# A transformer block on eight cores: negated mean on Pool, tile order at two places, and new places for the slices of the output projection

## The chip, the cores and the metric

The kernel runs on all 8 cores of one Trainium2 chip; each core computes one of eight samples and shares nothing with the others but the chip. The metric is the device time of the slowest core, in microseconds. Engines: PE (TensorE, matmul), ACT (ScalarE), DVE (VectorE), Pool (GpSimd), SP (SyncE, here only a queue of DMA issues). Each engine runs its own list of instructions in the order in which it was written; semaphores tie the lists together.

## The reference

For x of 2048 tokens by 2048 features per core, all weights shared:

```python
xn = layernorm(x)                       # no affine part
# attention branch: s
Xn = layernorm(xn) * gamma + beta       # a layernorm of a layernorm
Q, K, V = split(Xn @ W_in + b_in)
K, V = rotary(K), rotary(V)             # on the first 1024 columns
A = 0.5 * sum_over_tokens_free(cos_sim(K) * cos_sim(V)) + 0.5   # one number per feature
s = (A * Q) @ W_out + b_out + xn
# gated MLP on int weights: f
f = down(silu(gate(xn)) * up(xn))       # W = (wq - 128) * scale, hidden 5632
out = x + s * silu(f)
```

## The kernel before

The program is written by hand as five lists, one per engine. Order on an engine is the order of the code; DMA loads are issued by SP (x, biases, stores) and by Pool (all weights, with a cast to bf16 on the way). `t` counts tiles of 128 tokens times chunks of 512 columns.

**Stage 1, K and V (to 569 us).** For each of 16 token tiles `il`: SP loads `x_t[il % 3]` (1 MB); DVE takes `bn_stats` of four slices and aggregates them to mean and variance in `mvA` (`stats`); ACT makes the two reciprocal deviations `rstdA` and `rrA` (`rsq`); Pool writes (x - mean) * rr in bf16 to `xn2b` (`scale_x2`); PE transposes it 16 times (`transposes_x2`); ACT and DVE evict each half to `xn2T` with gamma and beta (`evac_x2`). PE multiplies each tile with a K chunk and a V chunk (16 matmuls of 512 columns each), DVE adds the biases (`kb`, `vb`), multiplies them (`pst`), SP stores the product. Four chunks `ci` are done; only during the first are x tiles loaded. In that chunk DVE's order in each step is `stats(il + 3)`, `kv(0, il)`, `evac_x2(il + 2)`, and SP's is `load_x(il + 3)`, the wait for the product `v_pq`, and its store. Pool issues the second pair of K and V weights behind `scale_x2(4)`.

**Stage 2, Q (569 to 820 us).** 16 blocks `m` of 64 matmuls with `wqB[m % 3]`, evicted by ACT to `qT`. Between blocks PE does `token_sum`, ten matmuls with one output row each, which reduce the stored products `p_t` (two buffers) over tokens. Behind the 16th sum DVE builds the row A (`v_a`), which goes through memory to `a_T` and scales the rows of `W_out` in `woB` (`scale_wo`).

**Stage 3, output projection (820 to 1116 us).** 4 chunks `j` of 512 output columns by 16 token tiles. For each `t`: SP loads `x_y` (256 KB), Pool writes the plain layernorm to `xs` (f32), ACT copies it to `xnb` (bf16), PE transposes it (4 times) for the MLP and multiplies 16 times with `woB`, DVE copies the transposes to `xnT`, adds the bias `boB` and then the PSUM tile to `xs`, SP stores it. SP's order per step is `load_xy(t + 2)`, then the wait for `v_s` of tile t, then the store. All of `x_y`, `xs`, `xnb` have three, three and two buffers. Pool issues the weights `woB` of chunk 2 and 3 at t = 16 and 32, ahead of that tile's layernorm, behind a wait for `t_y`.

**Stages 4 and 5, MLP (from 1116 us).** 44 blocks of gate and up projections, then the down projection in 64 tiles. The change does not touch them.

The buffers of the stages share memory: stage 3's small buffers lie where stage 2 has `wqB[0]` to `wqB[2]` (12 KB a partition, at the region's start) and then `p_t[0]` and `p_t[1]` (5 KB each).

Of the kernel before, what the change touches and what calls it, by code (L numbers as in the profile page):

```python
# [6 lines left out]
F32 = mybir.dt.float32  # L7
# [3 lines left out]
ALU = mybir.AluOpType  # L11
# [3 lines left out]
D = 2048  # L15
# [3 lines left out]
NT = S // 128  # L19
# [8 lines left out]
def build_program():  # L28
# [40 lines left out]
    idtb = G.al("idtb", [128, 128], BF16)  # L69
    cst = G.al("cst_sb", [128, NC_CST], F32)  # L70
    mvA = G.al("mvA", [128, NT, 2], F32)
    rstdA = G.al("rstdA", [128, NT], F32)
    rrA = G.al("rrA", [128, NT], F32)
    lnS = G.al("lnS", [128, 4], F32)
# [50 lines left out]


    xnT = Region(A0, 64 * KB).al("xnT", [128, NKT, S], BF16)
    RC = Region(C0, 24 * KB)
    x_y = [RC.al(f"x_y{i}", [128, 512], F32) for i in range(3)]
    xs = [RC.al(f"xs{i}", [128, 512], F32) for i in range(3)]  # L130
    xnb = [RC.al(f"xnb{i}", [128, 512], BF16) for i in range(2)]
    boB = RC.al("boB", [128, D], F32)
    RD = Region(D0, LIMIT - D0)
    woB = [RD.al(f"woB{i}", [128, NKT, 512], BF16) for i in range(2)]
    wgB, wuB = [], []
# [25 lines left out]
    def sem(name):  # L161
        return nc.alloc_semaphore(name)
# [10 lines left out]
    d_p = [sem("d_p0"), sem("d_p1")]  # L173
    d_as, d_aT = sem("d_as"), sem("d_aT")
    d_wo = [sem("d_wo0"), sem("d_wo1")]
    d_bo = sem("d_bo")
    d_xy = [sem(f"d_xy{i}") for i in range(3)]
    d_ss = [sem(f"d_ss{i}") for i in range(3)]
    d_wf = [sem("d_wf0"), sem("d_wf1")]
# [24 lines left out]
    def row(ap):  # L204
        return ap.rearrange("(o d) -> o d", o=1)

    def prog_sync(e):
# [15 lines left out]
            e.dma_start(rop[n % 2], rope[CHUNKS[2 + n // 16], n % 16]).then_inc(d_rop[n % 2], 16)  # L223

        load_x(0)
        e.dma_start(cst, cst_in).then_inc(d_cst, 16)
        load_x(1)
        load_bias(0)
        load_x(2)
        for ci in range(4):  # L230
            for il in range(NT):
                t = ci * 16 + il
# [37 lines left out]
            e.dma_start(x_y[t % 3], x_in[il * 128:(il + 1) * 128,  # L270
                                         j * 512:(j + 1) * 512]).then_inc(d_xy[t % 3], 16)

        e.wait_ge(t_q, 64)
        e.dma_start(boB, row(b_out).broadcast_to([128, D])).then_inc(d_bo, 16)
        load_xy(0)
        load_xy(1)
        for t in range(64):
            if t + 2 < 64:
                load_xy(t + 2)
            e.wait_ge(v_s, t + 1)  # L280
            e.dma_start(s_scr[t // 16, t % 16], xs[t % 3]).then_inc(d_ss[t % 3], 16)

# [49 lines left out]
    def prog_gpsimd(e):  # L332
        def scale_x2(il):
            e.wait_ge(d_x[il % 3], 16 * (il // 3 + 1))
            e.wait_ge(a_rr, il + 1)
            if il >= 2:
                e.wait_ge(t_tp, 2 * (il - 1))
            e.tensor_scalar(xn2b[il % 2], x_t[il % 3], mvA[:, il, 0:1], rrA[:, il:il + 1],  # L338
                            ALU.subtract, ALU.mult).then_inc(g_x2, 1)

        e.dma_start(idtb, ident_in).then_inc(d_id, 16)
        c0 = CHUNKS[0]
# [49 lines left out]
        for t in range(64):  # L392
            if t in (16, 32):
                load_wo(t // 16 + 1)
            il = t % 16
            e.wait_ge(d_xy[t % 3], 16 * (t // 3 + 1))
            if t >= 3:
                e.wait_ge(d_ss[t % 3], 16 * (t // 3))
            e.tensor_scalar(xs[t % 3], x_y[t % 3], mvA[:, il, 0:1], rstdA[:, il:il + 1],  # L399
                            ALU.subtract, ALU.mult).then_inc(g_xs, 1)  # L400

        def load_wd(q, s):
            e.dma_start(wdB[q % 2][:, s * SEG:(s + 1) * SEG, :],
# [19 lines left out]
    def prog_vector(e):  # L423
# [7 lines left out]
        def stats(il):  # L431
            st = bnst[il % 2]
            e.wait_ge(d_x[il % 3], 16 * (il // 3 + 1))
            for c in range(4):
                e.bn_stats(st[:, c * 6:(c + 1) * 6],  # L435
                           x_t[il % 3][:, c * 512:(c + 1) * 512]).then_inc(v_bn, 1)
            e.wait_ge(v_bn, 4 * il + 4)
            e.bn_aggr(mvA[:, il, :], st).then_inc(v_mv, 1)

        def evac_x2(il):  # L440
            src = psb[5 + 2 * (il % 2)]
# [100 lines left out]
        for j in range(4):  # L542
            for il in range(NT):
                t = j * 16 + il
                e.wait_ge(t_xt, t + 1)
                e.tensor_copy(xnT[:, 4 * j:4 * j + 4, il * 128:(il + 1) * 128],
                              psb[4 + t % 4][:, 0:512].rearrange("p (q t) -> p q t", q=4)
                              ).then_inc(v_xt, 1)
                e.wait_ge(g_xs, t + 1)
                e.wait_ge(a_xb, t + 1)  # L550
                if t == 0:
                    e.wait_ge(d_bo, 16)
                own(e.tensor_tensor(xs[t % 3], xs[t % 3], boB[:, j * 512:(j + 1) * 512], ALU.add))
                e.wait_ge(t_y, t + 1)
                e.tensor_tensor(xs[t % 3], xs[t % 3], ps[t % 4], ALU.add).then_inc(v_s, 1)
                if il >= 8 and j < 3:
                    if il == 8:
                        e.wait_ge(d_wo[(j + 1) % 2], 16 * ((j + 1) // 2 + 1))
                    scale_wo(j + 1, 2 * (il - 8))
                    scale_wo(j + 1, 2 * (il - 8) + 1)  # L560
                if t == 60:
                    sub_wf(0)
# [134 lines left out]
    def prog_tensor(e):  # L697
# [13 lines left out]
                ins.then_inc(t_tp, 1)  # L711

        transposes_x2(0)
        transposes_x2(1)
        for ci in range(4):
            slot = ci % 2
            if ci >= 1:
                e.wait_ge(d_w[slot], 32 * ((ci + 1) // 2))
            for il in range(NT):
                t = ci * 16 + il  # L720
                if ci == 0:
                    e.wait_ge(a_x2, il + 1)
                    e.wait_ge(v_x2, il + 1)
                if t >= 2:
                    e.wait_ge(v_k, t - 1)
                for k in range(NKT):
                    if t == 0 and k % 4 == 0:
                        e.wait_ge(d_wk0[k // 4], 16)
                    ins = e.matmul(ps[(2 * t) % 4], xn2T[:, k, il * 128:(il + 1) * 128],  # L729
                                   wkB[slot][:, k, :], start=(k == 0), stop=(k == NKT - 1))  # L730
                ins.then_inc(t_k, 1)
                if t >= 2:
                    e.wait_ge(v_v, t - 1)
                for k in range(NKT):
                    if t == 0 and k % 4 == 0:
                        e.wait_ge(d_wv0[k // 4], 16)
                    ins = e.matmul(ps[(2 * t + 1) % 4], xn2T[:, k, il * 128:(il + 1) * 128],  # L737
                                   wvB[slot][:, k, :], start=(k == 0), stop=(k == NKT - 1))
                ins.then_inc(t_v, 1)
                if ci == 0 and il + 2 < NT:  # L740
                    transposes_x2(il + 2)
# [14 lines left out]
        for m in range(NKT):  # L756
            e.wait_ge(d_wq[m % 3], 16 * (m // 3 + 1))
            for n in range(4):
# [10 lines left out]
                    ins = e.matmul(ps[g % 3], wqB[m % 3][:, k, :], xn2T[:, k, n * 512:(n + 1) * 512],  # L769
                                   start=(k == 0), stop=(k == NKT - 1))  # L770
                ins.then_inc(t_q, 1)
            if 2 <= m < 10:
                token_sum(2 * (m - 2))
                token_sum(2 * (m - 2) + 1)

        e.wait_ge(v_a, 1)
        for j in range(4):
            for il in range(NT):
                t = j * 16 + il
                e.wait_ge(a_xb, t + 1)  # L780
                if t >= 4:
                    e.wait_ge(v_xt, t - 3)
                for q in range(4):
                    ins = e.transpose(psb[4 + t % 4][:, q * 128:(q + 1) * 128],
                                      xnb[t % 2][:, q * 128:(q + 1) * 128], idtb)
                ins.then_inc(t_xt, 1)
                if il == 0:
                    e.wait_ge(v_wo, j + 1)
                if t == 0:
# [3 lines left out]
                for k in range(NKT):  # L793
                    ins = e.matmul(ps[t % 4], qT[:, k, il * 128:(il + 1) * 128],  # L794
                                   woB[j % 2][:, k, :], start=(k == 0), stop=(k == NKT - 1))
                ins.then_inc(t_y, 1)

        for m in range(NHT):
            e.wait_ge(v_wf, m + 1)
# [135 lines left out]
```

## Time and profile before

| what | us |
|---|---|
| the runs | 3023.78, 3397.63, 2999.17 (median 3023.78) |
| the profiled execution | 3000.21 |
| its slowest core (core 3), first to last instruction | 2998.5 |
| the other cores | 2970.1 to 2995.9 |
| PE busy on core 3 | 2801.2 (93%) |
| Pool busy | 346.9 (12%) |
| DVE busy | 784.0 (26%) |

All rows below are of core 3. Busy time is summed from first to last; what matters for an edit is which wait ends last where it acts.

### The profile page before, as it was taken

The page shows a single profiled execution, that of the slowest core. Times are in us where ns is not written, and L with a number is a line of the kernel's source. Part 1 is how long each engine was busy: PE and PEld are TensorE (multiplying, and loading weights), DVE is VectorE, ACT ScalarE, POOL GpSimd, SP SyncE. Part 2 cuts the span into 40 slices and gives each one's busy share as a digit, 9 for nine tenths or more (in the row PEclk, how much of TensorE's full clock was granted, in tenths as well). Part 3 has the DMA queues.
Part 4 walks back from the last instruction along what each step waited for, and adds up shares of the span by engine and source line. Part 5 has one row for each costly group of instructions (what it writes and reads, how often), then busy time and mean ns, then how long its engine had stood idle before and what let it go on. Part 6 is the DMA issues. An engine that isn't in the chain of part 4 may idle for free.

```text
span 2998.5 us, 33892 instructions; the slowest of 8 cores (2970.1 to 2998.5 us)
## 1 busy us (share of the span) xinstructions
PE 2801.2 (93%) x13136; PEld 1270.4 (42%) x13136; DVE 784.0 (26%) x1319; ACT 415.1 (14%) x852; POOL 346.9 (12%) x239
## 2 busy tenths in 40 slices
PE   5589999989988899999999999999999899958999
PEld 2234444434433344444444444444444344423444
DVE  4453366400044431111111111111111133312332
ACT  3242133211111111111110111110011000000000
POOL 6460000000054440000000000000000000000000
PEclk8799999999999999999999999999999999979999
DMA  7524532445144431222222122222241877785762
GB/s 163 132 85 83 97 92 66 99 111 125 41 118 134 141 109 38 50 53 48 42 51 53 38 51 53 48 42 51 53 76 37 162 169 172 168 205 175 163 157 71
DMA packets 109504, 286.49 MB, mean 96 GB/s; under 512 B 14113, under 2 KB 37793, under 8 KB 100769
## 3 DMA queue, kind: packets, MB, share of 16 engines
q0 software_dynamic: 22320, 125.87, 24.0%
q1 hardware_dynamic: 87026, 158.46, 16.8%
q8 instruction: 106, 1.74, 0.2%
q14 instruction: 52, 0.43, 0.0%
HBM read 354.56 MB, written 55.58 MB: 137 GB/s over the span
## 4 chain that ended last, share of the span: by engine, by line
PE 72%; DMA 20%; DVE 3%; POOL 2%; SPq 2%; issue 1%; ACT 0%; DVEq 0%; ACTq 0%; POOLq 0%
PE ps L815 20%; PE ps L810 20%; DMA out<-s_f 10%; PE ps L826 9%; PE ps L769 7%; PE ps L737 5%; PE ps L729 5%; PE ps L794 3%; DMA x_t<-x 3%; DMA x_y<-x 3%; POOL xs L399 1%; DVE bnst L435 1%; DMA rop<-rope 1%; DMA wvB<-wv 1%; DMA p_t<-p_scr 1%
## 5 line engine op out<-in xcount | busy, mean ns | idle before, releaser
L826 PE MATMUL ps<-wdB,hT 128*128 128x512 bf16 x2816 | 614.4, 381 | 48.8 <-DMA hT<-h_scr 40.4
L815 PE MATMUL ps<-xnT,wuB 128*128 128x512 bf16 x2816 | 636.5, 379 | 0.0
L810 PE MATMUL ps<-xnT,wgB 128*128 128x512 bf16 x2816 | 636.5, 379 | 0.0
L826 PEld LDWEIGHTS ps<-wdB,hT 128*128 128x128 bf16 x2816 | 276.7, 98 | 386.3 <-issue 58.5
L810 PEld LDWEIGHTS ps<-xnT,wgB 128*128 128x128 bf16 x2816 | 275.6, 98 | 332.2
L815 PEld LDWEIGHTS ps<-xnT,wuB 128*128 128x128 bf16 x2816 | 275.5, 98 | 332.3
L692 ACT ACTIVATE sig<-ps,cst_sb 128x512 f32<-128x512 f32 x176 | 120.9, 687 | 1097.1 <-PE ps L810 1097.1
L729 PE MATMUL ps<-wkB,xn2T 128*128 128x512 bf16 x1024 | 242.0, 391 | 7.8 <-DVE kb L460 7.7
L794 PE MATMUL ps<-woB,qT 128*128 128x512 bf16 x1024 | 239.7, 389 | 1.4 <-DVE woB L526 1.4
L737 PE MATMUL ps<-wvB,xn2T 128*128 128x512 bf16 x1024 | 234.5, 382 | 6.5 <-DMA wvB<-wv 6.5
L769 PE MATMUL ps<-xn2T,wqB 128*128 128x512 bf16 x1024 | 224.4, 381 | 0.0
L581 DVE SCALAR_TENSOR_TENSOR hT<-ps,cst_sb,sig 128x512 bf16<-128x512 f32 x88 | 66.1, 751 | 536.6 <-PE ps L815 536.6
L581 DVE SCALAR_TENSOR_TENSOR hst<-ps,cst_sb,sig 128x512 bf16<-128x512 f32 x88 | 66.1, 751 | 492.2 <-PE ps L815 492.2
L399 POOL TENSOR_SCALAR xs<-x_y,mvA,rstdA 128x512 f32<-128x512 f32 x64 | 140.9, 2202 | 176.0 <-DMA x_y<-x 175.9
L729 PEld LDWEIGHTS ps<-wkB,xn2T 128*128 128x128 bf16 x1024 | 102.2, 101 | 133.7 <-issue 22.9
L737 PEld LDWEIGHTS ps<-wvB,xn2T 128*128 128x128 bf16 x1024 | 100.2, 98 | 130.0 <-issue 10.8
L367 POOL DMA_DIRECT2D wgB<-wg x44 | 23.3, 530 | 1122.2 <-PE ps L815 1122.2
L769 PEld LDWEIGHTS ps<-xn2T,wqB 128*128 128x128 bf16 x1024 | 100.1, 98 | 124.1 <-issue 6.4
L794 PEld LDWEIGHTS ps<-woB,qT 128*128 128x128 bf16 x1024 | 99.8, 100 | 113.4 <-issue 12.2
L338 POOL TENSOR_SCALAR xn2b<-x_t,mvA,rrA 128x2048 bf16<-128x2048 f32 x16 | 121.8, 7613 | 80.3 <-ACT rrA L628 80.3
L695 ACT ACTIVATE fst<-fst 128x512 f32<-128x512 f32 x64 | 40.3, 629 | 627.0 <-DVE fst L597 627.0
L597 DVE TENSOR_TENSOR fst<-ps,sdB 128x512 f32<-128x512 f32 x64 | 44.1, 689 | 267.7 <-PE ps L826 267.7
(68 smaller groups left out, 1088.9 us busy)
## 6 DMA issues: line engine op xcount, KB each, us to landing
wdB<-wd POOLq DMA_DIRECT2D x32, 1408.0 KB, 28.4
wgB<-wg POOLq DMA_DIRECT2D x44, 512.0 KB, 5.7
wuB<-wu POOLq DMA_DIRECT2D x44, 512.0 KB, 7.8
x_t<-x SPq DMA_DIRECT2D x16, 1024.0 KB, 5.6
x_y<-x SPq DMA_DIRECT2D x64, 256.0 KB, 3.3
s_scr<-xs SPq DMA_DIRECT2D x64, 256.0 KB, 2.3
s_f<-s_scr SPq DMA_DIRECT2D x64, 256.0 KB, 2.9
x_f<-x SPq DMA_DIRECT2D x64, 256.0 KB, 3.8
```

The lines of the kernel that those rows point to most:

```text
L338: e.tensor_scalar(xn2b[il % 2], x_t[il % 3], mvA[:, il, 0:1], rrA[:, il:il + 1], ALU.subtract, ALU.mult).then_inc(g_x2, 1)
L399: e.tensor_scalar(xs[t % 3], x_y[t % 3], mvA[:, il, 0:1], rstdA[:, il:il + 1], ALU.subtract, ALU.mult).then_inc(g_xs, 1)
L581: e.scalar_tensor_tensor(dst, ps[(2 * g + 1) % 8], suP[:, m:m + 1], sig[g % 2], ALU.mult, ALU.mult).then_inc(v_h, 1)
L597: e.tensor_tensor(fst[t % 2], ps[t % 8], sdB[q % 2], ALU.mult).then_inc(v_fd, 1)
L692: e.activation(sig[g % 2], ps[(2 * g) % 8], AF.Silu, scale=sgP[:, m:m + 1]).then_inc(a_g, 1)
L729: ins = e.matmul(ps[(2 * t) % 4], xn2T[:, k, il * 128:(il + 1) * 128], wkB[slot][:, k, :], start=(k == 0), stop=(k == NKT - 1))
L737: ins = e.matmul(ps[(2 * t + 1) % 4], xn2T[:, k, il * 128:(il + 1) * 128], wvB[slot][:, k, :], start=(k == 0), stop=(k == NKT - 1))
L769: ins = e.matmul(ps[g % 3], wqB[m % 3][:, k, :], xn2T[:, k, n * 512:(n + 1) * 512], start=(k == 0), stop=(k == NKT - 1))
L794: ins = e.matmul(ps[t % 4], qT[:, k, il * 128:(il + 1) * 128], woB[j % 2][:, k, :], start=(k == 0), stop=(k == NKT - 1))
L810: ins = e.matmul(ps[(2 * g) % 8], wgB[m % 2][:, k, :], xnT[:, k, n * 512:(n + 1) * 512], start=(k == 0), stop=(k == NKT - 1))
L815: ins = e.matmul(ps[(2 * g + 1) % 8], wuB[m % 2][:, k, :], xnT[:, k, n * 512:(n + 1) * 512], start=(k == 0), stop=(k == NKT - 1))
L826: ins = e.matmul(ps[t % 8], hT[il // 4][:, k, (il % 4) * 128:(il % 4 + 1) * 128], wdB[q % 2][:, k, :], start=(k == 0), stop=(k == NHT - 1))
```

## The change

Five edits. (1) DVE writes the negated mean to a new tile `nmA`, behind a wait for its own aggregate, and both layernorms of Pool add it instead of subtracting the mean. (2) The first K tile stands ahead of the second set of transposes, and SP loads x tile 1 ahead of the constants and x tile 2 ahead of the first bias. (3) Token sums start one Q block later. (4) In stage 3 the buffers are laid out anew: `xs` and `xnb` lie on `wqB[1]` and `wqB[2]`, `x_y` and the bias on `p_t`; so SP loads x and bias without the wait for the last Q group, and Pool starts when PE has done 60 of 64 groups. The bias comes in four slices of 512 columns in two buffers. (5) At tile 0 of stage 3 the matmuls stand ahead of the transposes.

```diff
@@ buffers of stage 3
-    RC = Region(C0, 24 * KB)
-    x_y = [RC.al(f"x_y{i}", [128, 512], F32) for i in range(3)]
+    RC = Region(C0 + 4 * KB, 20 * KB)
     xs = [RC.al(f"xs{i}", [128, 512], F32) for i in range(3)]
     xnb = [RC.al(f"xnb{i}", [128, 512], BF16) for i in range(2)]
-    boB = RC.al("boB", [128, D], F32)
+    x_y = [RC.al(f"x_y{i}", [128, 512], F32) for i in range(3)]
+    boB = [RC.al(f"boB{i}", [128, 512], F32) for i in range(2)]
@@ SP
         load_x(0)
+        load_x(1)
         e.dma_start(cst, cst_in).then_inc(d_cst, 16)
-        load_x(1)
+        load_x(2)
         load_bias(0)
-        load_x(2)
...
-        e.wait_ge(t_q, 64)
-        e.dma_start(boB, row(b_out).broadcast_to([128, D])).then_inc(d_bo, 16)
+        def load_bo(j):
+            if j >= 2:
+                e.wait_ge(v_s, 16 * (j - 1))
+            e.dma_start(boB[j % 2], row(b_out[j * 512:(j + 1) * 512])
+                        .broadcast_to([128, 512])).then_inc(d_bo[j % 2], 16)
+
+        load_bo(0)
         load_xy(0)
         load_xy(1)
         for t in range(64):
             if t + 2 < 64:
                 load_xy(t + 2)
+            if t % 16 == 2 and t < 48:
+                load_bo(t // 16 + 1)
@@ Pool
-            e.tensor_scalar(xn2b[il % 2], x_t[il % 3], mvA[:, il, 0:1], rrA[:, il:il + 1],
-                            ALU.subtract, ALU.mult).then_inc(g_x2, 1)
+            e.tensor_scalar(xn2b[il % 2], x_t[il % 3], nmA[:, il:il + 1], rrA[:, il:il + 1],
+                            ALU.add, ALU.mult).then_inc(g_x2, 1)
...
+            if t == 0:
+                e.wait_ge(t_q, 60)
+                for i in (1, 2):
+                    e.wait_ge(d_wq[i], 16 * 5)
...
-            e.tensor_scalar(xs[t % 3], x_y[t % 3], mvA[:, il, 0:1], rstdA[:, il:il + 1],
-                            ALU.subtract, ALU.mult).then_inc(g_xs, 1)
+            e.tensor_scalar(xs[t % 3], x_y[t % 3], nmA[:, il:il + 1], rstdA[:, il:il + 1],
+                            ALU.add, ALU.mult).then_inc(g_xs, 1)
@@ DVE
-            e.bn_aggr(mvA[:, il, :], st).then_inc(v_mv, 1)
+            own(e.bn_aggr(mvA[:, il, :], st))
+            e.tensor_scalar(nmA[:, il:il + 1], mvA[:, il, 0:1], -1.0, None,
+                            ALU.mult).then_inc(v_mv, 1)
@@ PE
         transposes_x2(0)
-        transposes_x2(1)
...
+                if t == 0:
+                    transposes_x2(1)
...
-            if 2 <= m < 10:
-                token_sum(2 * (m - 2))
-                token_sum(2 * (m - 2) + 1)
+            if 3 <= m < 11:
+                token_sum(2 * (m - 3))
+                token_sum(2 * (m - 3) + 1)
```

What stands on PE in a row at the start of stage 1, before (`xn2b` are the scaled tiles, `wkB` and `wvB` the K and V weights):

```order
L709 MATMUL ps<-idtb,xn2b_68 128x128 x16
L709 MATMUL ps<-idtb,xn2b_69 128x128 x16
L729 MATMUL ps<-wkB_61,xn2T 128x512 x16
L737 MATMUL ps<-wvB_63,xn2T 128x512 x16
L709 MATMUL ps<-idtb,xn2b_68 128x128 x16
```

and after:

```order
L723 MATMUL ps<-idtb,xn2b_69 128x128 x16
L742 MATMUL ps<-wkB_62,xn2T 128x512 x16
L723 MATMUL ps<-idtb,xn2b_70 128x128 x16
L752 MATMUL ps<-wvB_64,xn2T 128x512 x16
L723 MATMUL ps<-idtb,xn2b_69 128x128 x16
```

The first K group has moved ahead of the transposes of tile 1, which now stand between K and V of tile 0.

On PE at the start of stage 3, before (`wqB` are Q's weights, `xnb` the bf16 layernorm, `woB` the output weights):

```order
L769 MATMUL ps<-xn2T,wqB_88 128x512 x64
L784 MATMUL ps<-idtb,xnb_102 128x128 x4
L794 MATMUL ps<-woB_105,qT 128x512 x16
L784 MATMUL ps<-idtb,xnb_103 128x128 x4
L794 MATMUL ps<-woB_105,qT 128x512 x16
```

and after:

```order
L784 MATMUL ps<-xn2T,wqB_89 128x512 x64
L813 MATMUL ps<-woB_107,qT 128x512 x16
L796 MATMUL ps<-idtb,xnb_100 128x128 x4
L796 MATMUL ps<-idtb,xnb_101 128x128 x4
L813 MATMUL ps<-woB_107,qT 128x512 x16
```

Behind the last Q block there now stand the 16 matmuls of tile 0, which read no layernorm, and both first transposes come behind them.

On SP at the same place, before:

```order
L263 DMA a_T<-a_scr 128x16x1 [waits d_as]
L274 DMA boB<-b_out 128x2048 [waits t_q]
L270 DMA x_y_96<-x 128x512
L270 DMA x_y_97<-x 128x512
L270 DMA x_y_98<-x 128x512
L281 DMA s_scr<-xs_99 128x512 [waits v_s]
```

and after:

```order
L264 DMA a_T<-a_scr 128x16x1 [waits d_as]
L277 DMA boB_105<-b_out 128x512
L271 DMA x_y_102<-x 128x512
L271 DMA x_y_103<-x 128x512
L271 DMA x_y_104<-x 128x512
L289 DMA s_scr<-xs_97 128x512 [waits v_s]
```

The wait for the Q groups (`t_q`) is gone from the bias load, so nothing stands between `a_T` and the first three x loads.

## Rows read from the trace of the kernel before

**Rows 1.** The page's first line: span of the slowest core.

```profile
span 2998.5 us, 33892 instructions; the slowest of 8 cores (2970.1 to 2998.5 us)
```

**Rows 2.** PE's waits to 1120 us: who for whom, total us, times, longest.

```profile
PE ps L709 <- POOL xn2b L338: 74.4, 14, 25.3
PE ps L784 <- ACT xnb L686: 43.6, 25, 8.9
PE ps L751 <- DMA p_t<-p_scr: 8.7, 2, 5.2
```

**Rows 3.** Timeline, one round of stage 1: start, duration, engine, line, operation, [idle].

```profile
181.78 0.67 SPq L212 DMA_DIRECT2D x_t<-x  x1
...
187.24 2.47 DVE L435 BATCH_NORM_STATS2 bnst<-x_t 128x6 f32<-128x512 f32 x4 [3.99 <-DMA x_t<-x]
...
189.81 0.26 DVE L438 BATCH_NORM_AGGREGATE mvA<-bnst 128x2 f32<-128x24 f32 x1
189.99 0.68 DVE L460 TENSOR_TENSOR kb<-ps,bkB 128x512 f32<-128x512 f32 x1
...
191.45 0.69 DVE L470 TENSOR_TENSOR pst<-kb,vb 128x512 bf16<-128x512 f32 x1 [0.17 <-DVE vb L464]
...
192.72 0.33 SPq L212 DMA_DIRECT2D x_t<-x  x1
```

**Rows 4.** Timeline, start of stage 3.

```profile
819.33 0.69 ACT L680 ACTIVATE qT<-ps,cst_sb 128x512 bf16<-128x512 f32 x1 [2.77 <-PE ps L769]
...
828.51 5.00 PE L794 MATMUL ps<-woB,qT 128*128 128x512 bf16 x16
...
833.57 3.62 PE L794 MATMUL ps<-woB,qT 128*128 128x512 bf16 x16
...
834.80 0.38 SPq L270 DMA_DIRECT2D x_y<-x  x1
...
838.07 2.07 POOL L399 TENSOR_SCALAR xs<-x_y,mvA,rstdA 128x512 f32<-128x512 f32 x1 [6.28 <-DMA x_y<-x]
...
841.06 0.38 PE L784 MATMUL ps<-idtb,xnb 128*128 128x128 bf16 x4 [0.20 <-ACT xnb L686]
```

**Rows 5.** PE's timeline late in stage 3: two waits, three tiles apart.

```profile
1066.06 0.38 PE L784 MATMUL ps<-idtb,xnb 128*128 128x128 bf16 x4 [0.65 <-ACT xnb L686]
...
1078.28 0.38 PE L784 MATMUL ps<-idtb,xnb 128*128 128x128 bf16 x4 [1.03 <-ACT xnb L686]
```

**Rows 6.** The instructions of tile `xs`, then `xn2b`: durations in ns, minimum, median, maximum.

```profile
L399 POOL TENSOR_SCALAR xs<-x_y,mvA,rstdA x64: 2062/2073/2644, 825.2 to 1106.2; 128x512 f32<-128x512 f32 x64
...
L338 POOL TENSOR_SCALAR xn2b<-x_t,mvA,rrA x16: 7227/7756/7759, 10.8 to 202.0; 128x2048 bf16<-128x2048 f32 x16
```

**Rows 7.** PE's timeline behind the two loads of `woB`: its four long waits.

```profile
898.18 0.59 PE L784 MATMUL ps<-idtb,xnb 128*128 128x128 bf16 x4 [4.33 <-ACT xnb L686]
...
913.81 0.58 PE L784 MATMUL ps<-idtb,xnb 128*128 128x128 bf16 x4 [5.77 <-ACT xnb L686]
...
976.70 0.58 PE L784 MATMUL ps<-idtb,xnb 128*128 128x128 bf16 x4 [4.33 <-ACT xnb L686]
...
992.20 0.58 PE L784 MATMUL ps<-idtb,xnb 128*128 128x128 bf16 x4 [5.64 <-ACT xnb L686]
```

**Rows 8.** PE's last transposes of stage 1.

```profile
210.19 1.05 PE L709 MATMUL ps<-idtb,xn2b 128*128 128x128 bf16 x16 [0.96 <-POOL xn2b L338]
```

**Rows 9.** The chain that ended last, loads of x tiles 6 and 7; Pool's timeline.

```profile
62.04 5.66 DMA x_t<-x
73.18 27.81 DMA x_t<-x
...
68.47 0.60 POOL L350 DMA_DIRECT2D wkB<-wk  x1
```

**Rows 10.** Timeline, first K group and the last quarter of the first V group.

```profile
29.23 5.55 PE L729 MATMUL ps<-wkB,xn2T 128*128 128x512 bf16 x16
...
46.02 1.86 PE L737 MATMUL ps<-wvB,xn2T 128*128 128x512 bf16 x4 [0.59 <-DMA wvB<-wv]
```

**Rows 11.** Timeline of stage 2: load of `woB`, a token sum, scaling of `woB`.

```profile
625.21 0.54 POOL L373 DMA_DIRECT2D woB<-wo  x1
...
645.51 2.29 PE L751 MATMUL ps<-p_t,wvec 128*1 128x512 bf16 x5 [5.20 <-DMA p_t<-p_scr]
...
748.39 4.29 DVE L526 TENSOR_SCALAR woB<-woB,a_T 128x512 bf16<-128x512 bf16 x16 [7.18 <-DMA a_T<-a_scr]
```

## What I expect of the change, and why

> **What bounds the kernel now.** I read the page's first lines and the execution's own time first: the slowest core spans 2998.5 us [rows 1], the execution took 3000.21 us, so 1.7 us lie around the span. The table of PE's waits up to 1120 us comes second. It shows where the change can act: 74.4 us on Pool's `xn2b`, 43.6 us on ACT's `xnb` (which waits for Pool's `xs` in turn) and 8.7 us on `p_t` [rows 2]. After 1120 us nothing is edited, and I carry 1880 us over as they are. Third comes the timeline of one round of each loop, since a wait on Pool does not say that Pool sets the pace.
>
> In stage 1 it does not. One round runs from the issue of an `x_t` load at 181.78 to the next at 192.72, 10.94 us. In between lie the transfer, `bn_stats` from 187.24, the aggregate at 189.81, the `kb`, `vb` and `pst` operations of an older tile to 192.1, and SP's store, behind which the next load stands in SP's queue [rows 3]. No Pool operation is in that ring. PE waits for Pool there, but Pool waits for x, and x for the ring. In the output projection Pool is in the ring: the load of tile t+2 goes out once tile t-1 is finished (834.80), Pool starts at 838.07, ACT follows, and PE transposes at 841.06 with 0.20 us of wait [rows 4]. Meanwhile PE has only three tiles of work: two of its waits lie 12.22 us apart (1066.06, 1078.28), and 1.03 us of that is wait, so its work is 11.19 us, 3.7 a tile [rows 5]. So PE loses about 1 us in three tiles, and only a shorter load, Pool or ACT step removes it.
>
> **The change, part by part.** (a) *Start of the output projection.* Before, x is loaded behind the last Q group; ACT ends that group's eviction at 819.33 + 0.69 = 820.02, yet the first output matmul starts at 828.51, runs 5.00 us where the next tile's take 3.62, and the fourth transposes stand at 841.06 [rows 4]. After, x and bias slices are loaded behind `v_a`, 60 us earlier (see f), and Pool works under the last `wq` block (64 matmuls, 14 us at 3.62 for 16); the matmuls of tile 0 need only ACT's last eviction: start 820.1, end 823.6. Its transposes end at 823.8. DVE's copy and two adds (at most 0.68 each, and 0.17 for its own wait [rows 3]) end about 826.0, and behind SP's store the next load goes out at 826.5 instead of 834.80. Adding the old 6.26 us from load to transposes (841.06 - 834.80) gives 832.8 instead of 841.06: **-8.3 us**. PE is ready then at 831.2, so 1.4 us of that is again wait. The wait of Pool for `t_q` 60 has nothing behind it but the remaining `xs`, since all `wq` loads are queued ahead of it.
>
> (b) *The negated mean on DVE.* It is inside stage 1's ring. Today `kb` starts 0.18 us after the aggregate starts, overlapped with it (189.81, 189.99). Now the aggregate must end (0.26), the engine's own wait adds 0.17 as before `pst` [rows 3], and the one-column operation takes at least its issue, which I put at 0.15 from that same 0.18 spacing: 0.58 - 0.18 = 0.4 us a round. Of 12 rounds (`x_t` loads 4 to 15) about ten are not swallowed by the weight burst described under (d): **+4 us**. Ends: 0.2 and 0.7 us a round, +2 to +8.
>
> (c) *Add and multiply instead of subtract and multiply on Pool.* The trace has no Pool add. The present form takes 2.07 us for 512 columns and 7.76 for 2048 [rows 6]; the difference is 3.7 ns a column, far above DVE's 0.68 us for an operation of 512 columns [rows 3]. The lower end is DVE's 0.68 us (a saving of 1.39), the upper end no saving at all; a loss is priced among the rivals. That Pool's price is 3 times DVE's for the same width and not for its start (the 2048 form costs 3.7 times the 512 one) says the loop per element is slow, and that is the part another pair of operations can change. I take a saving of 1.2 us, near the fast end: from there on the ring (12.2 - 1.2 = 11.0) is no longer than PE's 11.2, and the sum hardly depends on it.
> The Trainium skill (GPSIMD Engine Reference, Engine selection) has one-input work on Pool at roughly line rate; the trace disagrees by several times for subtract and multiply, which would fit a form off the fast path, and by that rule the saving would be at the fast end.
> Terms with 1.2 us (and 7.76 x 1.2/2.07 = 4.5 us for 2048 columns): the small waits of the projection are 43.6 - 8.9 at its start - 20.1 in the four long ones (4.33, 5.77, 4.33, 5.64, behind the two loads of `woB`) = 14.6 us in the other 20 places [rows 2, 7]; all but about half a microsecond go, **-14**. The wait left under (a) goes too, **-1.2**. Each of the two weight bursts holds two long waits; the second ends with an x load that lands at a time of its own (behind `woB`) plus Pool plus ACT, so each burst gives back one Pool saving, **-2.4**. In stage 1 the last scaled tile holds up PE's last transposes at 210.19 by 0.96, and the wait for Pool before every earlier tile pushed PE to that point [rows 2, 8], so a Pool op that is 4.5 shorter moves the end of the stage by **-4.5**.
>
> (d) *The second pair of K and V weights.* Pool issues it at 68.47, behind `scale_x2(4)`; x tile 7, issued behind that at 73.18, takes 27.81 us instead of the 5.66 of tile 6 [rows 9]. Bytes are the same; issued 4.5 us earlier, in a stretch with a single 1 MB load in flight, they end earlier: **-4.5**. Unchanged Pool: 0.
>
> (e) *K tile 0 ahead of the second transposes.* The K matmuls run from 29.23 to 34.8, right behind these transposes, and V waits for its weights until 46.02 in any case [rows 10]. K may start some us earlier; if its weights then hold it to the same end, the transposes, DVE's eviction, `bn_stats` of tile 3 and Pool's `scale_x2(3)` move back by up to 7 us. Cover: the 11 us from 34.8 to V's weights. Nothing gained or lost: **0**; were V's weights there at 35, it would cost up to 2 us. x tile 1 goes ahead of the constants on SP, one issue of 0.4 us, under the same cover: 0.
>
> (f) *Token sums one `wq` block later.* PE's 8.7 us on `p_t` come from one collision: the 4 MB of `woB` issued by Pool at 625.21 beside the two `p_t` loads that the sums just ended have freed; the next sums wait there, the first until 645.51 [rows 2, 11]. After the change, sums 0 and 1 end at that same time and free `p_t` for sums 2 and 3, needed at the same time: the same wait with other numbers, **0**; taken away it would be 8.7. `v_a` comes one block, 16 us, later; scaling `woB`, 4.29 us from 748.39 [rows 11], then ends by 770, well before 820.
>
> (g) *Bias in slices.* Three more issues on SP, each 0.38 us [rows 4], behind an x load and ahead of a wait for `v_s`: hidden. The slice at t = 18 adds 256 KB behind the 4 MB of `woB`; its cover is the wait for x there; uncovered 1 us. **0**.
>
> **Sum**: -8.3 + 4 - 14 - 1.2 - 2.4 - 4.5 - 4.5 = -31 us on 3000.2: **2969 us**. The runs shown are 2999.17 and 3023.78 beside it, and a median can lie some 0.5% above the profiled one; I write 2972.
>
> **Rivals.**
> - *Pool costs the same with add.* Then only (a) and (b) remain: -8.3 + 4 = -4, 2996 us. For it: nothing in the trace tells one arithmetic operation of Pool from another. Against it: the price per column above. 0.30.
> - *Pool gets halfway.* Saving 0.69 and 2.6 us: (a) -9.0, small waits -11 (each cut by 0.69 at most), bursts -1.4, stage 1 -2.6 -2.6, DVE +4: 2978 us. The Trainium skill (GPSIMD Engine Reference, Key points) calls VectorE about two times faster for elementwise work, which gives 1.4 us for the operation, this case. 0.16.
> - *The faster Pool brings the weight burst into x tile 6.* Its load goes out at 62.04 and takes 5.66 us [rows 9]; the weights' data start some 2 us behind their issue. With a saving beyond 3 us the burst overlaps the tail of that load. If x then is starved as tile 7 is now, tile 7 comes a whole transfer behind the burst: the 4.5 under (d) turns into +5, total 2979 us. It decides between savings of 3 and 5 us, just where I am. 0.15, taken out of the forecast's share.
> - *Slower: the new pair is the slow one on Pool.* From +0.2 us on an `xs` operation the gain of 4 is used up (20 rounds x 0.2). At double the price, 4.1 and 15.5 us, 20 rounds cost +41, bursts +4, and stage 1 gets Pool as its bound, 15.5 + 1 us against 10.94 in 12 rounds, +65: about 3100 us. Only the lack of any row for it speaks for it. 0.05.
> - *The change does not do what it says* (the first matmul still waits, for the copied `xs` or for `woB`): (a) is 0, 2977 with the fast Pool. 0.03.
>
> **How the numbers follow.** Forecast 0.31, burst rival 0.15, halfway 0.16, the same price 0.30, slower 0.05, no early start 0.03. The first three lie between 2965 and 2980. Low end: 2969 less 4 for the shortest Pool op and cheap DVE term, less 0.5% of scatter: 2948. High end: 2996 with +4 from (b)'s upper end and 0.7% of scatter: 3020. 2% of this time, 60 us, is about what a measurement of this kernel can tell from no change. No case but the slow Pool passes it on either side; a faster verdict needs twice the forecast gain: faster 0.05, same 0.90, slower 0.05.
>
> **What would show it.** In the changed profile: the mean of the `xs` operation (0.9 us by my value, 2.07 by the first rival) and of `xn2b` (3.3); the first output matmul at Q's end + 0.9 us and at full clock; PE's waits on `xnb` at some 17 us instead of 43.6; stage 1's round at 11.3 us; PE's waits on `p_t` still near 8.7, at the fourth and fifth `wq` block; the wait for x tile 7 shorter by 4, or tile 6 long. I am wrong if Pool's operation is unchanged or longer, or if the loads in the projection slow down as Pool speeds up.

## The result, and the profile after

Over 17 runs of each kernel on the same chips, the ratio of the changed kernel to the one before is **0.9919** (95% interval 0.9898 to 0.9941), 24 us of 3000 less (18 to 31). The sum of the forecast was 31 us less, and the time it put down 2972 us. The lowest times are 2975.17 and 2998.18. The median of all its runs, 3108.44 beside 3008.22, can't be used: in ten of the 17 the cores of one die or both ran at a lower granted clock (0.81 to 0.97 in place of 0.98), and the ratio leaves such runs out.

The page of the changed kernel, from its slowest core (core 5): the span, and busy time by engine.

```profile
span 2978.7 us, 33934 instructions; the slowest of 8 cores (2950.3 to 2978.7 us)
...
PE 2807.7 (94%) x13136; PEld 1269.3 (43%) x13136; DVE 800.1 (27%) x1335; ACT 414.5 (14%) x852; POOL 174.2 (6%) x239
```

Pool's busy time has halved, 346.9 to 174.2 us. The operations of Pool's two tiles, durations in ns as minimum, median, maximum, answer to [rows 6]:

```profile
L411 POOL TENSOR_SCALAR xs<-x_y,nmA,rstdA x64: 757/767/1756, 813.2 to 1091.2; 128x512 f32<-128x512 f32 x64
...
L346 POOL TENSOR_SCALAR xn2b<-x_t,nmA,rrA x16: 2039/2047/2552, 11.1 to 210.8; 128x2048 bf16<-128x2048 f32 x16
```

Add and multiply takes 0.77 us for 512 columns and 2.05 for 2048, where subtract and multiply took 2.07 and 7.76. PE's waits to 1120 us, who for whom, total, times, longest, answer to [rows 2]:

```profile
PE ps L723 <- POOL xn2b L346: 50.9, 10, 19.8
PE ps L796 <- ACT xnb L700: 22.9, 11, 7.7
PE ps L742 <- DVE xn2T L459: 10.3, 9, 1.4
PE ps L766 <- DMA p_t<-p_scr: 8.7, 2, 5.8
```

The waits on `xnb` fell from 43.6 to 22.9 us, those on `p_t` stayed at 8.7, as foreseen. The waits on Pool in stage 1 fell too, from 74.4 to 50.9, and yet stage 1 became longer. The reason is on DVE. One round of the ring in the timeline, to be held against [rows 3]:

```profile
176.38 0.33 SPq L213 DMA_DIRECT2D x_t<-x  x1
...
181.84 2.48 DVE L447 BATCH_NORM_STATS2 bnst<-x_t 128x6 f32<-128x512 f32 x4 [4.00 <-DMA x_t<-x]
184.42 0.26 DVE L450 BATCH_NORM_AGGREGATE mvA<-bnst 128x2 f32<-128x24 f32 x1
184.79 0.15 DVE L451 TENSOR_SCALAR nmA<-mvA 128x1 f32<-128x1 f32 x1
184.97 0.69 DVE L474 TENSOR_TENSOR kb<-ps,bkB 128x512 f32<-128x512 f32 x1
...
186.19 2.05 POOL L346 TENSOR_SCALAR xn2b<-x_t,nmA,rrA 128x2048 bf16<-128x2048 f32 x1 [10.91 <-ACT rrA L642]
...
186.43 2.35 DVE L484 TENSOR_TENSOR pst<-kb,vb 128x512 bf16<-128x512 f32 x1 [0.17 <-DVE vb L478]
...
189.33 0.33 SPq L213 DMA_DIRECT2D x_t<-x  x1
```

The round lasts 12.95 us (176.38 to 189.33) instead of 10.94. The negated mean and its wait account for 0.37: `kb` starts 0.55 us behind the aggregate's start, not 0.18. The rest is `pst`: 2.35 us instead of 0.69. It starts 0.24 us after Pool's layernorm and ends only when that has ended. A `pst` of more than 1 us is called held below. In the kernel before, Pool often started first too, by 0.12 us, and `pst` was not held:

```profile
105.17 7.75 POOL L338 TENSOR_SCALAR xn2b<-x_t,mvA,rrA 128x2048 bf16<-128x2048 f32 x1 [25.52 <-ACT rrA L628]
105.28 0.69 DVE L470 TENSOR_TENSOR pst<-kb,vb 128x512 bf16<-128x512 f32 x1 [0.17 <-DVE vb L464]
```

In the changed kernel each core has one round with a lead of 0.15 us beside eight with 0.23 or 0.24, and there `pst` is held as well:

```profile
68.04 2.04 POOL L346 TENSOR_SCALAR xn2b<-x_t,nmA,rrA 128x2048 bf16<-128x2048 f32 x1 [7.59 <-ACT rrA L642]
68.19 2.42 DVE L484 TENSOR_TENSOR pst<-kb,vb 128x512 bf16<-128x512 f32 x1
```

The following table gives, for the median of the eight cores, the time of the last transposes of stage 1, the first and the last Q matmul, the first output matmul and the first gate matmul (each the start of the first or last instruction of its line):

| kernel | last transposes | first Q | last Q | first output | first gate | held `pst` per core |
|---|---|---|---|---|---|---|
| before | 207.7 | 563.1 | 812.6 | 822.3 | 1109.6 | 0 |
| changed | 215.7 | 572.1 | 821.5 | 822.8 | 1089.6 | 9 |

By these medians stage 1 lost 8 us, the start of the projection gained 8.4 (9.7 to 1.3), the projection itself (first output to first gate) 20.5, the whole 20 at the first gate. A difference of two medians mixes cores, so for stage 3 I use the median of the eight cores' own stretches from last Q to first gate: 299.3 us before, 269.7 in the changed kernel. Behind the first gate nothing moved: gate and up take 1215.5 and 1215.6 us.

### The profile page after: what moved, and what is told of

It reads as the page before. It is cut to its first block, busy times and chain, and to the rows that moved or that the text cites. A ratio compares the mean times of both kernels' runs of the same rounds, so it can differ in the third digit from the quotient of the medians.

```text
span 2978.7 us, 33934 instructions; the slowest of 8 cores (2950.3 to 2978.7 us)
## 1 busy us (share of the span) xinstructions
PE 2807.7 (94%) x13136; PEld 1269.3 (43%) x13136; DVE 800.1 (27%) x1335; ACT 414.5 (14%) x852; POOL 174.2 (6%) x239
## 3 DMA queue, kind: packets, MB, share of 16 engines
q1 hardware_dynamic: 87458, 158.46, 16.7%
## 4 chain that ended last, share of the span: by engine, by line
PE 81%; DMA 13%; DVE 3%; issue 1%; SPq 1%; POOL 0%; ACT 0%; DVEq 0%; ACTq 0%; POOLq 0%
PE ps L836 20%; PE ps L831 20%; PE ps L847 16%; PE ps L784 7%; PE ps L813 6%; PE ps L742 5%; PE ps L752 5%; DMA out<-s_f 4%; DMA x_t<-x 3%; DMA x_y<-x 2%; DVE bnst L447 1%; DMA rop<-rope 1%; DMA wvB<-wv 1%; DMA wdB<-wd 1%; DMA p_t<-p_scr 1%
## 5 line engine op out<-in xcount | busy, mean ns | idle before, releaser
L742 PE MATMUL ps<-wkB,xn2T 128*128 128x512 bf16 x1024 | 250.2, 400 | 29.0 <-DVE xn2T L459 10.3
L614 DVE TENSOR_TENSOR s_f<-s_f,fst 128x512 f32<-128x512 f32 x64 | 44.3, 693 | 129.4 <-DMA s_f<-s_scr 88.0
L569 DVE TENSOR_TENSOR xs<-xs,ps 128x512 f32<-128x512 f32 x64 | 44.0, 688 | 124.5 <-PE ps L813 124.4
```

The costliest lines, as they stand in the source:

```text
L614: own(e.tensor_tensor(s_f[t % 3], s_f[t % 3], fst[t % 2], ALU.mult))
```

## The experiments

In the results below, "stage 1" is the time of the last transposes, median of the cores, as in the table, from one execution of each kernel. Each ratio is to the kernel before, run beside it on the same chip; the experiments ran on three different chips.

**Pool's layernorm behind DVE's product.**

```diff
             e.wait_ge(a_rr, il + 1)
+            if il >= 3:
+                e.wait_ge(v_pq, il - 2)
```

> The changed kernel, with one more wait on Pool: scale_x2(il) from tile 3 on waits until DVE has finished the K times V product pst of tile il-3, so that Pool's layernorm and DVE's pst no longer run at the same time. Theory 1 (in stage 1 the add form of Pool, once started, holds DVE's pst until it ends: 2.35 us instead of 0.69, and pst is in the ring that sets stage 1's pace): every pst takes 0.69 us, a round falls from 12.9 to about 11.3 us, the last transposes of stage 1 stand near 200 us instead of 213 to 219, and the whole is 12 to 16 us shorter than the changed kernel (ratio to the kernel before about 0.987 instead of 0.992), although Pool starts 0.7 us later in each round. Theory 2 (stage 1 is longer for the new DVE operation and its wait alone): rounds stay at 12.9 us and the ratio at 0.992 or above.

Measured: ratio 0.9884 (0.9856 to 0.9912), stage 1 at 208.4, no `pst` held. In its timeline `pst` comes first:

```profile
136.37 0.69 DVE L486 TENSOR_TENSOR pst<-kb,vb 128x512 bf16<-128x512 f32 x1 [0.17 <-DVE vb L480]
...
137.29 2.05 POOL L348 TENSOR_SCALAR xn2b<-x_t,nmA,rrA 128x2048 bf16<-128x2048 f32 x1 [8.96 <-DVE pst L486]
```

A wait *added* to Pool makes stage 1 7 us shorter, and its rounds last 11.2 us, as expected. By the ratio alone this kernel can't be told from the changed one, since the intervals overlap (0.9884, 0.9919). The time had been lost to the two running together, not to the negated mean alone. The gain was 7 us rather than 12 to 16. Part of the rest is that the loads moved with Pool: the second pair of weights is issued at 63.3 instead of 61.6, and the statistics of x tile 6 start at 98.0 instead of 95.9 (medians of the cores).

**Subtract and multiply in stage 1 only.**

```diff
-            e.tensor_scalar(xn2b[il % 2], x_t[il % 3], nmA[:, il:il + 1], rrA[:, il:il + 1],
-                            ALU.add, ALU.mult).then_inc(g_x2, 1)
+            e.tensor_scalar(xn2b[il % 2], x_t[il % 3], mvA[:, il, 0:1], rrA[:, il:il + 1],
+                            ALU.subtract, ALU.mult).then_inc(g_x2, 1)
```

> The changed kernel with Pool's old form, subtract and multiply by the mean itself, in stage 1 only; the negated mean is still computed and used in stage 3. Theory 1 (collision with the fast form): pst is back at 0.69 us, rounds at 10.94 + 0.37 = 11.3 us, last transposes near 211 us, so the slow Pool form makes the kernel faster than the changed one: ratio about 0.990. Theory 2 (the negated mean's operation and wait are the loss): rounds stay near 12.9 us and the slower Pool adds its 5.7 us twice, ratio about 0.995.

Measured: ratio 1.0000 (0.9987 to 1.0013), stage 1 at 244.1. Both theories fell. With the old form `pst` is held as well, and for longer:

```profile
140.09 7.24 POOL L346 TENSOR_SCALAR xn2b<-x_t,mvA,rrA 128x2048 bf16<-128x2048 f32 x1 [8.12 <-ACT rrA L642]
...
140.32 4.95 DVE L484 TENSOR_TENSOR pst<-kb,vb 128x512 bf16<-128x512 f32 x1 [0.17 <-DVE vb L478]
...
145.83 0.33 SPq L213 DMA_DIRECT2D x_t<-x  x1
```

Pool leads by 0.23 us, `pst` takes 4.95 us, and the next x load goes out late. So it is not the fast form that holds DVE. What the two kernels share and the kernel before lacks is the lead.

**Subtract and multiply in both stages** (the edit above in both places; the negated mean is computed and not used).

> The changed kernel with subtract and multiply on Pool in both stages; the negated mean is still computed, but nobody reads it. It tells the share of everything but the Pool form. By the sum of the prediction (early start of the projection -8.3, DVE operation +4, the rest 0): ratio 0.9985, first output matmul 1.3 us behind Q's end, PE's waits on xnb near 36 us. Rival (the early start gives nothing lasting, since the first x tiles are followed by the same ring): ratio 1.000 or above and waits on xnb near 44.

Measured: ratio 1.0091 (1.0055 to 1.0126), stage 1 at 243.4. The expectation of 0.9985 missed by 32 us, which is the same loss in stage 1 as in the run before: nine held `pst` a core at 4.26 us extra are 38 us. The early start is there (first output matmul 1.3 us behind the last Q instead of 9.8), but the projection behind it is longer, 292.7 against 289.5 us, and from last Q to first gate 5.3 us are left (294.0 against 299.3). PE's waits on `xnb`, expected near 36 us, are 43.9 in the median core against 45.9 before, as the rival had them; its "nothing lasting" did not hold.

**The new form alone, in the kernel before** (negated mean on DVE and add and multiply on Pool, no order and no buffer moved).

> The kernel before with the negated mean and Pool's add and multiply alone; no order and no buffer is moved. Theory 1: stage 1 loses (last transposes about 8 us later than before, pst at 2.35 us in most rounds), stage 3 gains 15 to 18 us (small waits gone, bursts shorter), together about -8 us, ratio 0.997. Rival (the gain in stage 3 needs the new buffers and the early start): stage 3 gains under 5 us and the ratio is 1.002 or above.

Measured: ratio 0.9964 (0.9938 to 0.9989). Stage 1 at 218.9, 11 us later than before, with 9 held `pst` a core; last Q to first gate takes 278.2 us instead of 299.3. The gain in stage 3 needs no new buffers, and the loss in stage 1 no new order. Of the two shares of stage 3, this run gives 21 us to the fast form, more than the 15 to 18 expected.

**Without the negated mean** (the changed kernel's order, buffers and early start, Pool's old form).

```diff
-            own(e.bn_aggr(mvA[:, il, :], st))
-            e.tensor_scalar(nmA[:, il:il + 1], mvA[:, il, 0:1], -1.0, None,
-                            ALU.mult).then_inc(v_mv, 1)
+            e.bn_aggr(mvA[:, il, :], st).then_inc(v_mv, 1)
```

> The changed kernel without its first edit altogether: no negated mean on DVE, subtract and multiply on Pool in both stages; order, buffers and early start stay. Theory 3 (the negated mean's operation lets Pool start 0.23 us ahead of DVE's pst where it had 0.12, and with that lead pst is held; the Pool form only sets how long): pst is 0.69 us again although Pool is as slow as in the last runs (where it was held for 4.95 us), the last transposes stand near 205 to 208 us instead of 243, and the ratio is 0.997, the early start alone. Theory 1 as first put (a matter of the fast form) has no account of the 4.95 us seen with the slow one. Rival (the new order of K tile and transposes or of the x loads caused the loss): last transposes stay near 240 us and the ratio near 1.009.

Measured: ratio 0.9959 (0.9926 to 0.9992), stage 1 at 208.8 instead of 243.4, no `pst` held but one of 1.11 us on one core. Pool still starts first, by 0.13 us:

```profile
127.85 7.76 POOL L345 TENSOR_SCALAR xn2b<-x_t,mvA,rrA 128x2048 bf16<-128x2048 f32 x1 [2.76 <-ACT rrA L639]
127.98 0.69 DVE L481 TENSOR_TENSOR pst<-kb,vb 128x512 bf16<-128x512 f32 x1 [0.17 <-DVE vb L475]
```

Between this kernel and the one of ratio 1.0091 lies only an operation of 0.15 us with its wait, and it costs 35 us. The third theory (the lead decides whether `pst` is held, the form only for how long) stands. The early start with the rest of the order is worth 12 us here by the ratio (2 to 22); from last Q to first gate it is 292.1 against 299.3.

**The negated mean on ACT.**

```diff
+            e.activation(nmA[:, il:il + 1], mvA[:, il, 0:1], AF.Copy, scale=-1.0)
             e.activation(rstdA[:, il:il + 1], ln_x, AF.Exp, scale=-0.5)
```

(and the aggregate as in the last diff)

> The changed kernel with the negated mean computed by ACT (a copy with scale -1 in its chain for the tile) instead of DVE; DVE's aggregate releases ACT as in the kernel before. Theory 3: DVE's order and times are those of before, Pool starts later by ACT's extra operation, 0.1 to 0.25 us, thus behind or with pst: no pst is held, a round is 10.9 to 11.0 us, and the ratio is about 0.984 to 0.986, a little better than with the wait on Pool (0.988). Rival (pst and the fast form collide whenever they overlap at all): pst at 2 us or more in most rounds, ratio 0.990 or above.

Measured: ratio 0.9858 (0.9807 to 0.9908), stage 1 at 201.6, no `pst` held.

```profile
135.69 0.26 DVE L450 BATCH_NORM_AGGREGATE mvA<-bnst 128x2 f32<-128x24 f32 x1
...
136.68 0.20 ACT L639 ACTIVATE nmA<-mvA 128x1 f32<-128x1 f32 x1
...
137.30 2.56 POOL L346 TENSOR_SCALAR xn2b<-x_t,nmA,rrA 128x2048 bf16<-128x2048 f32 x1 [8.48 <-ACT rrA L641]
137.33 0.69 DVE L482 TENSOR_TENSOR pst<-kb,vb 128x512 bf16<-128x512 f32 x1 [0.17 <-DVE vb L476]
```

ACT's operation takes 0.20 us and puts Pool's start 1.61 us behind the aggregate's; `pst` follows by 0.03. The two overlap fully, DVE loses nothing, and Pool's operation takes 2.56 us instead of 2.05, which nobody waits for. The rival (overlap as such is the cost) is out. Its interval overlaps that of the changed kernel at the edge; stage 1, 14 us shorter, tells the two apart. This is the change without its loss.

**The K and V tile ahead of the statistics.**

```diff
@@ DVE
-                if ci == 0 and il + 3 < NT:
-                    stats(il + 3)
                 kv(ci, il)
+                if ci == 0 and il + 3 < NT:
+                    stats(il + 3)
@@ ACT
-                if ci == 0 and il + 3 < NT:
-                    rsq(il + 3)
                 squares(ci, il)
                 if ci == 0 and il + 2 < NT:
                     evac_x2(il + 2)
+                if ci == 0 and il + 3 < NT:
+                    rsq(il + 3)
```

> The changed kernel with another order in stage 1: in each step DVE does the K and V tile il before the statistics of tile il+3 (before: behind them), and ACT its squares and eviction before the deviations of tile il+3. The ring load, statistics, kb, vb, pst, store, next load is cut, since pst no longer waits for an x load. If that ring sets the pace of stage 1, as the prediction had it: rounds of 9.5 to 10 us instead of 12.9, last transposes near 180 us instead of 216, ratio 0.978 to 0.982, and pst is not held since Pool works elsewhere in the round. Rival (PE, Pool and the evictions form a ring just as long): rounds stay above 11 us and the ratio at 0.988 or above.

Measured: ratio **0.9779** (0.9715 to 0.9843), stage 1 at 179.9, no `pst` held. Rows of one round, and the load two rounds on:

```profile
124.89 3.62 PE L742 MATMUL ps<-wkB,xn2T 128*128 128x512 bf16 x16
...
132.13 0.69 DVE L478 TENSOR_TENSOR vb<-ps,bkB 128x512 f32<-128x512 f32 x1 [1.61 <-PE ps L752]
...
132.69 3.62 PE L742 MATMUL ps<-wkB,xn2T 128*128 128x512 bf16 x16
...
133.00 0.69 DVE L484 TENSOR_TENSOR pst<-kb,vb 128x512 bf16<-128x512 f32 x1 [0.17 <-DVE vb L478]
...
133.61 2.46 DVE L447 BATCH_NORM_STATS2 bnst<-x_t 128x6 f32<-128x512 f32 x4
...
134.25 0.33 SPq L213 DMA_DIRECT2D x_t<-x  x1
...
136.65 2.11 DVE L459 TENSOR_SCALAR xn2T<-ps,cst_sb 128x128 bf16<-128x128 bf16 x8
...
150.95 0.33 SPq L213 DMA_DIRECT2D x_t<-x  x1
```

Behind `pst` the statistics of the next tile follow with no wait for x, and two rounds take 16.7 us, 8.35 each, less than the 9.5 to 10 expected. PE's own work for a tile, K group to K group without a wait (124.89 to 132.69), is 7.8, so little else is left in a round. The ring of loads that the prediction named as stage 1's bound was that bound. The ratio's interval is wide, and the 36 us that stage 1 lost (215.7 to 179.9) hold the end of the held `pst` too; the next run takes the two apart.

**Both together** (K and V first, negated mean on ACT).

> As the order with the K and V tile first, and the negated mean on ACT besides. DVE is shorter by 0.55 us a round; if the round is then set by DVE and the evictions it gains up to 6 us more, ratio 0.976 to 0.981; if PE or the loads set it, nothing.

Measured: ratio 0.9813 (0.9744 to 0.9882), stage 1 at 177.7. From the run before it can't be told apart (0.9779, intervals overlap); both beat the changed kernel. Where PE sets the round, 0.37 us of DVE are free. From the run with the mean on ACT it differs by the order alone, and neither has a held `pst`: stage 1 falls from 201.6 to 177.7, so the order is worth 24 us there, and the ratio goes from 0.9858 to 0.9813.

**Two single profiles for two terms of zero.** The token sums one block earlier again:

> The changed kernel with the token sums where they were, one Q block earlier. The prediction put their move at nothing, since the same weight load meets the two p_t loads that the block before has freed: PE's waits on p_t stay at 2 to 9 us depending on the core, and the Q stage's length (first to last Q matmul) at 248 us in the median core, as both kernels have it. Rival (the move took a collision away or brought one): the stage differs by 5 us or more.

Measured: the Q stage, first to last matmul, 248.9 us in the median core of the kernel before, 248.6 in the changed kernel and 248.6 here; PE's waits on `p_t` 6.1, 5.9 and 5.9 us. And the first transposes in their old order:

> The changed kernel with the transposes of tile 1 ahead of the first K tile again. The prediction put that order at nothing, under the cover of the wait for V's weights: the first V tile ends and x tile 4 is issued at 47 to 50 us as in the changed kernel. Rival (K first lets the start run ahead): the issue of x tile 4 comes 2 us or more later than in the changed kernel on most cores; other rival (it holds the start back): 2 us or more earlier.

Measured: x tile 4 is issued at 49.1 us here, 49.2 in the changed kernel and 49.3 in the kernel before, median of the cores; 9 `pst` a core held as in the changed kernel. Both moves are worth nothing that these profiles show.

## Why the prediction was right, and where it was wrong

The bound of stage 1, the bound of stage 3 and the size of the whole held; one term of stage 1 was missing, 10 to 15 us against a forecast of 31.

- **(a) Early start, -8.3.** Held in place and size: the first output matmul stands 1.3 us behind the last Q instead of 9.8, at full clock.

```profile
826.78 0.69 ACT L694 ACTIVATE qT<-ps,cst_sb 128x512 bf16<-128x512 f32 x1 [2.77 <-PE ps L784]
...
827.61 3.61 PE L813 MATMUL ps<-woB,qT 128*128 128x512 bf16 x16 [0.93 <-ACT qT L694]
...
833.93 0.38 SPq L271 DMA_DIRECT2D x_y<-x  x1
...
837.44 0.77 POOL L411 TENSOR_SCALAR xs<-x_y,nmA,rstdA 128x512 f32<-128x512 f32 x1 [21.94 <-DMA x_y<-x]
...
839.13 0.38 PE L796 MATMUL ps<-idtb,xnb 128*128 128x128 bf16 x4 [0.33 <-ACT xnb L700]
```

  What it keeps depends on the ring behind it. From last Q to first gate, the form being the old one, the two experiments give -5.3 and -7.2 us (one execution each), against the -8.3 of the sum. The load for tile 3 goes out 6.5 us after the end of ACT's last eviction (827.47 to 833.93), as the sum had it, and its transposes wait 0.33 us; with the old form, small waits of the ring then take part of the lead back.
- **(b) Negated mean, +4.** Its own price was right, 0.37 us a round for 0.4. Its effect was not. The step that failed is the cost of this edit to the ring, "0.4 us a round" and nothing beside it: I took DVE's and Pool's operations of a round as independent, and the new operation moved Pool from 0.12 to 0.23 us ahead of `pst`. Nine rounds with `pst` 1.66 us longer are 15 us of DVE, in none of my cases. The run with the mean on ACT measures operation and hold together: stage 1 at 201.6 instead of 215.7, 14 us for the +4 of the sum, so **+10 us** that the sum did not have. I had looked for contention where x was loaded (the burst rival) and not where two engines read the same memory.
- **(c) Pool's form.** The operation saves 1.30 and 5.7 us, where I took 1.2 and 4.5. The small waits of stage 3 (those below 2.4 us, from 840 us on) fell from 17.9 to 2.0 us in the median core, -16 for the -14 and -1.2 of the sum. The bursts behind `woB` gave nothing for -2.4:

```profile
890.94 0.58 PE L796 MATMUL ps<-idtb,xnb 128*128 128x128 bf16 x4 [3.03 <-ACT xnb L700]
...
907.54 0.58 PE L796 MATMUL ps<-idtb,xnb 128*128 128x128 bf16 x4 [7.71 <-ACT xnb L700]
```

  The first wait is 1.3 us shorter, but the second 1.9 longer [rows 7]. It ends with an x load that lands 0.6 us behind the weights (before: weights at 909.83, x at 910.48; changed: 904.89 and 905.52), and a PE that is ahead waits longer for the same landing. In the median core the four long waits are 18.9 us before and 19.4 after, and PE's waits on `xnb` end at 22.9 us on the slowest core where I had some 17. In stage 1 the form and the earlier weights (d) were to give 9.0 us; the run with the mean on ACT, which has both and no hold, is 6.1 shorter than the kernel before (207.7 to 201.6). The Trainium skill (GPSIMD Engine Reference, Engine selection: one-input work at roughly line rate) came near for the add form, 0.83 ns a column between 512 and 2048 columns (0.77 us for 512, beside 0.69 for DVE's product of the same width); for subtract, 3.4 ns a column, it did not hold.
- **(d) Second pair of weights, -4.5.** The two loads that [rows 9] and the prediction call x tiles 6 and 7 are those of tiles 5 and 6 (counted from 0; tile 4 is issued at 50.04 in the kernel before); their times are right. On the slowest core of each kernel the weights are issued at 59.35 instead of 68.47, and x tile 6 is there at 93.0 instead of 101.0. These two cores exaggerate: in the median core the issue moves from 66.5 to 61.6, 4.9 us, and the start of tile 6's statistics from 98.3 to 95.9, **-2.5 us** for -4.5. The rival that the burst catches the load ahead of it came in part. On four of the eight cores that load of tile 5 takes 5.3 to 5.8 us, as on all cores before (5.1 to 5.7), and on the other four 6.7 to 7.3; nowhere does it wait for the weights to end, which would have cost far more. On the slowest core it is issued 1.15 us ahead of the weights and takes 5.5 us:

```profile
58.20 0.33 SPq L213 DMA_DIRECT2D x_t<-x  x1
59.35 0.56 POOL L358 DMA_DIRECT2D wkB<-wk  x1
...
63.68 2.48 DVE L447 BATCH_NORM_STATS2 bnst<-x_t 128x6 f32<-128x512 f32 x4 [4.01 <-DMA x_t<-x]
...
71.17 0.34 SPq L213 DMA_DIRECT2D x_t<-x  x1
...
92.97 2.47 DVE L447 BATCH_NORM_STATS2 bnst<-x_t 128x6 f32<-128x512 f32 x4 [20.33 <-DMA x_t<-x]
```

- **(e), (f), (g), 0.** All three held: x tile 4 at the same time, `p_t` at the same wait, the bias slices nowhere in PE's waits.

In sum: stage 1 was to be 5 us shorter (-9 and +4) and is 8 longer (-6.1 and +14.1); stage 3 with its start was to be 26 shorter and is 29.6 shorter. The 24 us measured lie near the forecast by a miss and a surplus, not by every step being right. That the change contains the loss is shown by the run with the mean on ACT: stage 1 at 201.6 instead of 215.7, ratio 0.9858. The edge is narrow: over the eight cores of all twelve profiled kernels, 432 `pst` that started at most 0.13 us behind Pool's layernorm, or ahead of it, were not held, and 432 that started 0.15 to 0.24 us behind it all were. Open is what sets this edge.

## What to carry to other kernels

Before adding a small operation to one engine, look at what starts on another engine within a few tenths of a microsecond and reads or writes the same memory: the order of two starts can cost ten times the operation. When PE waits for an engine, follow that engine's own wait until a ring closes; here the ring was DVE's statistics ahead of a product on which the next load depended, and cutting it by order alone took stage 1 from 201.6 to 177.7 us, where the loss through `pst` was already gone, and from the changed kernel the same order took the ratio from 0.9919 to 0.9779, more than the whole change had brought. Where two arithmetic forms give the same result, time both on Pool.

## What the runs showed of the hardware

- Pool's f32 operation with two scalars per partition costs 2.07 and 7.24 us undisturbed for 512 and 2048 columns as subtract and multiply, 0.77 and 2.05 as add and multiply.
- DVE's product of two tiles in memory (0.69 us) beside a Pool operation: with `pst` first, or Pool ahead by 0.13 us or less, DVE is not held, and Pool takes up to 0.5 us longer (2.05 to 2.56, 7.24 to 7.76). With Pool ahead by 0.15 to 0.24, `pst` ends 0.5 us after the fast form's end (2.35 to 2.43 us), and takes 4.95 to 5.03 us in the 7.24 of the slow one. In the slow form the hold ends 5.2 us after Pool's start, before Pool's own end: a `pst` that starts 4.1 us behind it takes 1.11 us, and 20 that start 4.6 us or more behind take 0.69. The Trainium skill (SBUF — State Buffer, Who interferes with whom) has it that a DVE instruction with two inputs in SBUF contends with a Pool instruction that reads SBUF, and that the order of issue decides who waits; the traces agree that the two contend and that a small shift of the starts decides who waits, but by the starts in the trace the edge lies between 0.13 and 0.15 us of lead for Pool, not at zero. I had not weighed that rule for this change.
- A load of x of 1 MB took 21.8 us (71.17 to 92.97) when issued 11 to 12 us behind 8 MB of weights; a load of the same size issued 1 us ahead of them took 5.5 us on the slowest core, and up to 7.3 on others.
